# Context chunk 1 in a slot of its own, and all stages in one block

## What was changed

Context chunk 1 no longer shares raw buffer 0 with chunk 0. It gets a fourth buffer that lies in the space of `qlo`, and its load for the next pass is issued at the start of block 15, once all the pass's scores are made. The three blocks become one: `light_and_route` and `heavy` return programs for each engine, which follow those of the projection, with semaphore waits where the blocks' ends had been. The z loads, the transposes and the splits of the light stage's chunk 0 are put between the last tiles of the projection. The buffers of the later stages are laid out anew.

```diff
-RAW_SLOT = (0, 0, 1, 2, 0, 1)
+RAW_SLOT = (0, 3, 1, 2, 0, 1)
...
+        with ExitStack() as over_qlo:
+            raw_3 = sb("b_raw_3", [P, KT, CH], F32, over_qlo)
         qlo = sb("b_qlo", [P, HALF, N], F32R)
...
+                elif c == 1:
+
+                    if it:
+                        sp.wait_ge(scored, it * QK)
                 else:
 
-                    before = {0: -1, 1: 1, 4: 2, 5: 3}[c]
+                    before = {0: -1, 4: 1, 5: 3}[c]
...
+                    if j == BLOCKS - 1 and it < B * HALVES - 1:
+                        load_chunk(next_b, it + 1, 1)
                     sp.wait_ge(inverted, it * BLOCKS + j + 1)
                     sp.dma_start(r_row[j % 2].rearrange("(p t) -> p t", p=P),
                                  recip[:, j % 2, :]).then_inc(r_out[j % 2], 16)
-                    if j == BLOCKS - 1 and it < B * HALVES - 1:
-                        load_chunk(next_b, it + 1, 1)
...
             following.sp(sp)
+            light.sp(sp)
+            heavy.sp(sp)
```

The same two lines are added after `following` on each engine. In `project_out`:

```diff
     # SyncE
+            if c == LCHUNKS - 2:
+                light.sp(sp)
             store_z(c)
-        for u in range(2):
-            sp.wait_ge(z_stored[u], 16 * LCHUNKS // 2)
     # ScalarE, ahead of the statistics of the last chunk
+            if c == LCHUNKS - 1:
+                light.act(act)
             act.wait_ge(mean_done, c + 1)
     # VectorE, after each tile of x1; TensorE, after each tile of the product
+                if c == LCHUNKS - 1:
+                    light.dve(dve, t)
...
+                if c == LCHUNKS - 1:
+                    light.pe(pe, t)
```

More of the change, by code:

```diff
@@ L408, in attend_and_project @@
         w_loaded = sem("w_loaded")
-        raw_loaded = [sem(f"raw_loaded{n}") for n in range(3)]
+        raw_loaded = [sem(f"raw_loaded{n}") for n in range(4)]
         x_hi, x_lo = sem("x_hi"), sem("x_lo")
@@ L431, in attend_and_project @@
         PASSES = B * HALVES
+        projection = Projection(
+            *(ctx.enter_context(nc.semaphore("c_" + n)) for n in ("w_is_lo", "o_is_lo")),
+            [ctx.enter_context(nc.semaphore(f"c_z_stored{u}")) for u in range(2)],
+            *(ctx.enter_context(nc.semaphore("c_" + n)) for n in ("x1_done", "projected", "along_done", "scores_made")))
+        light, light_start, light_done = make_light(ctx, rest, light_ps, projection)
+        heavy = make_heavy(ctx, rest, heavy_ps, light_done)
         following = project_out(
@@ L719, in _ @@
                     pool.wait_ge(o_stored[s], it * 8 * 16 + 8 * 16)
+            light.pool(pool)
+            heavy.pool(pool)
         @block.scalar
@@ L819, in _ @@
             following.act(act)
+            light.act(act)
+            heavy.act(act)
         @block.vector
@@ L935, in _ @@
             following.dve(dve)
+            light.dve(dve)
+            heavy.dve(dve)
         @block.tensor
@@ L1075, in _ @@
             following.pe(pe)
-    return light_w, x1
+            light.pe(pe)
+            heavy.pe(pe)
 NT_B = N // P
@@ L1140, in by_token, with light_buffers @@
     return bass.IndirectOffsetOnAxis(slot[:, s, 0:1].bitcast(I32), 0)
-def light_and_route(nc, z_rows, x1, out, scores, score_row, slots, light_w, gamma, b1, b2, gamma_h, b1_h,
-                    w1_split, w2_split, weights, ranks, row, junk, slot, z, z_light, heavy_cols, w2_arrived, consts):
+def light_buffers(nc, stack):
+    cols = B * NT_B
+    sb = lambda name, shape, dt=F32: stack.enter_context(nc.sbuf_tensor("d_" + name, shape, dt))
+    g_hi, g_lo = sb("g_hi", [P, 2, ML, CH], F32R), sb("g_lo", [P, 2, ML, CH], F32R)
+    g = sb("g", [P, ML, CH])
+    routing = {n: sb(n, [cols, P]) for n in ("flat", "above", "e", "least")}
+    sb("beside", [P, 128])
+    small = {n: sb(n, shape, dt) for n, shape, dt in (
+        ("pick", [P, P], F32R), ("bias_row", [P, D], F32R), ("b2_in", [P, D], F32), ("gamma", [P, KT], F32),
+        ("b1", [P, ML], F32), ("chosen", [cols, P], F32), ("same", [cols, B, NT_B], F32),
+        ("apart", [cols, cols], F32), ("spread", [cols, cols], F32), ("own", [cols, cols], F32),
+        ("top1", [cols, 1], F32), ("top", [cols, 1], F32), ("part", [cols, 1], F32), ("level", [cols, 1], F32),
+        ("lg", [cols, 1], F32), ("base", [cols, 2], F32), ("one_minus", [P, cols], F32))}
+    return g, g_hi, g_lo, {**routing, **small}
@@ L1146, in light_and_route @@
+def light_and_route(nc, ctx, z_rows, out, scores, score_row, slots, gamma, b1, b2, gamma_h, b1_h,
+                    w1_split, w2_split, rest, ps, projection, consts):
     ident = consts["ident"]
     cols = B * NT_B
-    w1_hi, w1_lo, w2_hi, w2_lo = light_w
-    heavy_w1_hi, heavy_w1_lo, heavy_w2 = weights
-    heavy_gamma_col, heavy_b1_col = heavy_cols
+    x1, ranks, row, junk, slot, z = rest.x1, rest.ranks, rest.row, rest.junk, rest.slot, rest.z
+    w1_hi, w1_lo, w2_hi, w2_lo = rest.light_w
+    heavy_w1_hi, heavy_w1_lo, heavy_w2 = rest.w1_hi, rest.w1_lo, rest.w2_both
+    heavy_gamma_col, heavy_b1_col = rest.heavy_cols
@@ new lines, in light_and_route @@
+    z_hi, z_lo = rest.z_light
+    g, g_hi, g_lo, small = rest.light
+    (flat, above, e, least, pick, bias_row, b2_in, gamma_col, b1_col, chosen, same, apart, spread, own, top1, top,
+     part, level, lg, base, one_minus) = (small[n] for n in (
+        "flat", "above", "e", "least", "pick", "bias_row", "b2_in", "gamma", "b1", "chosen", "same", "apart",
+        "spread", "own", "top1", "top", "part", "level", "lg", "base", "one_minus"))
+    sem = lambda name: ctx.enter_context(nc.semaphore("d_" + name))
@@ new lines, in start_dve, with turn @@
+    def start_dve(dve, t):
+        for n in {1: (0, 1), 2: (2, 3)}.get(t, ()):
+            if n == 0:
+                dve.wait_ge(small_loaded, 32)
+                dve.wait_ge(projection.projected, (LCHUNKS - 1) * TILE)
+            turned_lo(dve, 0, n)
+    def turn(pe, c, n):
+        if c == LCHUNKS:
+            return
+        if n == 0:
+            pe.wait_ge(z_loaded[c % 2], 16 * (c // 2 + 1))
+        if c * KT + n >= 2:
+            pe.wait_ge(z_is_lo, c * KT + n - 1)
+        else:
+            pe.wait_ge(projection.x1_done, (LCHUNKS - 2) * TILE + n + 1)
+        for t in range(TILE):
+            last = pe.transpose(ps[:, TB + n % 2, t * P:(t + 1) * P], z[:, c % 2, t, n * P:(n + 1) * P],
+                                ident[:, :])
+        last.then_inc(turned, 1)
@@ new lines, in on_sp, with load_w2, load_w1, store_out @@
+    def on_sp(sp):
+        def load_w2(c):
+            sp.wait_ge(out_stored, 16 * (c + 1))
+            sp.dma_start(f32(heavy_w2[:, c].rearrange("p a m d -> p (a m d)")),
+                         w2_split[:, c].rearrange("p a m d -> p (a m d)")
+                         ).then_inc(w2_arrived if c < LCHUNKS - 1 else w2_last, 16)
+        def load_w1(n):
+            if n == KT:
+                sp.wait_ge(placed, 1)
+            to, k = (heavy_w1_hi, heavy_w1_lo)[n // KT], n % KT
+            sp.dma_start(f32(to[:, k, :]), w1_split[n // KT, :, k * FH:(k + 1) * FH]).then_inc(w1_arrived, 16)
+        def store_out(c):
+            sp.wait_ge(out_done, (c + 1) * TILE)
+            sp.dma_start(rows_of(out_rows, c), x1[:, c]).then_inc(out_stored, 16)
+        sp.wait_ge(projection.projected, LCHUNKS * TILE)
+        sp.wait_ge(projection.x1_done, LCHUNKS * TILE)
+        for c in range(LCHUNKS):
+            if c < LCHUNKS - 1:
+                load_w1(c if c < KT else c + 1)
+            if c + 2 < LCHUNKS:
+                load_z(sp, c + 2)
+            if c >= 3:
+                load_w2(c - 3)
+            if c >= 2:
+                store_out(c - 2)
+        load_w1(KT)
+        for c in range(LCHUNKS - 2, LCHUNKS):
+            load_w2(c - 1)
+            store_out(c)
+        load_w2(LCHUNKS - 1)
@@ new lines, in on_act, with hidden, exponent @@
+    def on_act(act):
+        def hidden(c, m):
+            act.wait_ge(mid_done, c * ML + m + 1)
+            if c:
+                act.wait_ge(g_is_lo, (c - 1) * ML + m + 1)
+            elif m == 0:
+                act.wait_ge(projection.along_done, LCHUNKS * TILE)
+            act.activation(g[:, m, :], ps[:, MB + m, :], ACT.Gelu, bias=b1_col[:, m:m + 1]).then_inc(g_done, 1)
+            act.wait_ge(g_done, c * ML + m + 1)
+            if c >= 2:
+                act.wait_ge(y_done, (c - 1) * TILE)
+            elif c == 0 and m == 0:
+                act.wait_ge(projection.z_stored[0], 16 * LCHUNKS // 2)
+            act.activation(g_hi[:, c % 2, m, :], g[:, m, :], ACT.Copy).then_inc(g_is_hi, 1)
+        def exponent(r):
+            act.wait_ge(lowered, r + 1)
+            act.activation(e[:, :], above[:, :], ACT.Exp).then_inc(exped, 1)
+        exponent(0)
+        act.wait_ge(b2_loaded, 32)
+        act.wait_ge(bias_made, 1)
+        act.activation(bias_row[0:1, :], b2_in[0:1, :], ACT.Copy).then_inc(bias_made, 1)
+        act.activation(bias_row[32:33, :], b2_in[32:33, :], ACT.Copy).then_inc(bias_made, 1)
+        for c in range(LCHUNKS):
+            hidden(c, 0)
```

(172 more changed lines are left out.)

996 lines of the change are left out of this document (400 added, 596 removed).

## The program it belongs to

```python
def attention(x, context, mask, Wq, Wkv, Wo):        # x: (4, 1024, 512), context: (4, 2048, 512)
    q = heads(x @ Wq); k, v = heads(context @ Wkv)
    attn = softmax(where(mask, q @ k.T * 64 ** -0.5, -inf))
    return merge(attn @ v) @ Wo

def ffn(x):                                          # light for all rows, heavy for 512 rows of each batch
    light_out = feedforward(x, gamma_l, w1_l, b1_l, w2_l, b2_l)      # hidden size 256
    scores = coor_descent(x @ routing_token, n_iters=50, k=576, eps=1.0)
    _, chosen = top_k(scores, 512)
    heavy_out = zeros.at[chosen].set(feedforward(x[chosen], ..._h))  # hidden size 2048
    return light_out + heavy_out

x = x + attention(layernorm(x), context, mask, Wq, Wkv, Wo)
x = x + ffn(layernorm(x))
```

## Baseline

| | before |
|---|---|
| median of 3 runs | 2589.52 us (2589.26 to 2589.92) |
| the profiled execution | 2588.58 us, span 2586.8 us |
| TensorE busy | 2475.1 us, 96% |
| VectorE busy | 2007.7 us, 78% |
| ScalarE busy | 1752.5 us, 68% |
| GpSimd busy | 717.2 us, 28% |
| granted TensorE clock, mean | 0.984 |

### One profiled run, no edit

The page is one execution under the profiler, slowest core; times in us unless marked ns, Lnnn a source line. Parts: engine busy times, 40 slices in busy tenths (PEclk is TensorE's granted clock), DMA queues, the critical chain, the costliest instruction groups (busy, mean ns, idle before and its releaser), DMA issues. The chain is left out here.

```text
span 2586.8 us, 43298 instructions
## 1 busy us (share of the span) xinstructions
PE 2475.1 (96%) x15584; PEld 2198.1 (85%) x15584; DVE 2007.7 (78%) x3842; ACT 1752.5 (68%) x3168; POOL 717.2 (28%) x951
## 2 busy tenths in 40 slices
PE   7999999999999999999999999999999688899998
PEld 7899899889988998898899889988997476688886
DVE  7898899889988987898899789988987585642232
ACT  6888688778877886888688778877886552111110
POOL 1254133303431441243143313422440013330110
PEclk9999999999999999999999999999999799899999
DMA  5123232313232213222132313131129456310110
GB/s 218 45 61 97 97 106 39 104 59 105 46 114 80 49 42 132 93 43 68 67 106 42 115 50 101 46 113 53 45 32 318 166 209 204 111 50 1 49 33 17
DMA packets 119324, 227.97 MB, mean 88 GB/s; under 512 B 33443, under 2 KB 43715, under 8 KB 115013
## 3 DMA queue, kind: packets, MB, share of 16 engines
q1 hardware_dynamic: 98980, 173.73, 22.2%
q0 software_dynamic: 20080, 51.45, 6.5%
q10 hardware_dynamic: 48, 0.02, 0.0%
HBM read 164.14 MB, written 61.00 MB: 87 GB/s over the span
## 5 line engine op out<-in xcount | busy, mean ns | idle before, releaser
L848 DVE TENSOR_TENSOR b_ptlo<-b_ps,b_pthi 128x512 fp32r<-128x512 f32 x1024 | 658.2, 683 | 102.0 <-ACT b_pthi L745 89.8
L745 ACT ACTIVATE b_pthi<-b_ps 128x512 fp32r<-128x512 f32 x1024 | 594.6, 596 | 147.3 <-PE b_ps L1008 114.5
L1008 PE MATMUL b_ps<-ident,b_probs 128*128 128x128 f32 x4096 | 593.6, 273 | 4.0 <-DVE b_ptlo L848 2.1
L1023 PE MATMUL b_ps<-b_pthi,b_vs 128*128 128x256 f32 x2048 | 590.1, 314 | 7.3 <-DVE b_ptlo L848 7.3
L734 ACT ACTIVATE b_probs<-b_probs,b_lowest 128x1024 f32<-128x1024 f32 x512 | 585.4, 1144 | 4.8 <-DVE b_lowest L835 4.6
L1023 PE MATMUL b_ps<-b_ptlo,b_vs 128*128 128x256 f32 x2048 | 526.5, 282 | 0.0
L1008 PEld LDWEIGHTS b_ps<-ident,b_probs 128*128 128x128 f32 x4096 | 475.3, 140 | 42.9 <-issue 6.9
L1023 PEld LDWEIGHTS b_ps<-b_pthi,b_vs 128*128 128x128 f32 x2048 | 388.1, 190 | 15.5 <-DVE b_ptlo L848 10.7
L1023 PEld LDWEIGHTS b_ps<-b_ptlo,b_vs 128*128 128x128 f32 x2048 | 392.1, 191 | 5.3
L835 DVE CUSTOM_DVE_ANT_0 b_probs<-b_ps,b_mask_add,b_lowest 128x1024 f32<-128x1024 f32 x256 | 327.6, 1280 | 30.6 <-DVE b_lowest L835 28.5
L988 PE MATMUL b_ps<-b_ks,b_qhi 128*128 128x512 f32 x1024 | 333.6, 407 | 8.2 <-DVE b_lowest L835 8.2
(11 more groups left out here) (182 smaller groups left out, 3718.1 us busy)
## 6 DMA issues: line engine op xcount, KB each, us to landing
b_raw<-ctxT SPq DMA_DIRECT2D x32, 1024.0 KB, 6.0
b_mask_in<-mask SPq DMA_DIRECT2D x64, 256.0 KB, 4.3
b_whi<-w_split SPq DMA_DIRECT2D x7, 1536.0 KB, 10.4
b_wlo<-w_split SPq DMA_DIRECT2D x7, 1536.0 KB, 15.2
w_split<-b_piece_hi POOLq DMA_DIRECT2D x76, 128.0 KB, 2.6
w_split<-b_piece POOLq DMA_DIRECT2D x76, 128.0 KB, 3.0
b_raw<-x SPq DMA_DIRECT2D x8, 1024.0 KB, 8.0
xnT<-b_raw SPq DMA_DIRECT2D x8, 1024.0 KB, 4.6
```

The costliest lines, as they stand in the source:

```text
L745: act.activation(pthi[:, g % RING, :], ps[:, TB + g % TBANKS, :], ACT.Copy).then_inc(pt_hi, 1)
L848: dve.tensor_tensor(ptlo[:, g % RING, :], ps[:, TB + g % TBANKS, :], f32(pthi[:, g % RING, :]), ALU.subtract).then_inc(pt_lo, 1)
L1008: last = pe.transpose(ps[:, TB + g % TBANKS, m * NB + nt * P:m * NB + (nt + 1) * P], probs[:, j % 2 * NT + nt, col:col + P], ident[:, :])
L1023: last = pe.matmul(ps[:, OB, 0:NB], vs[:, 2 * d + m, j % HALF, :], pt[:, v % RING, m * NB:(m + 1) * NB], start=(d == 0 and m == 0 and pt i ...
```

## Expected

TensorE was taken to bound the kernel, busy 2475 of 2587 us. Gains of 12 us (row-loading passes), 10 us (light's start) and 3.5 us (heavy's start) summed to 25.5 us, giving 2564 us, range 2556 to 2575 us.

## Timing with the edit

Change in run time: -0.76%.

| | before | after |
|---|---|---|
| median | 2589.72 us of 4 runs (2589.26 to 2590.92) | 2570.99 us of 4 runs (2566.89 to 2573.58) |
| ratio | | 0.9924 (95% interval 0.9909 to 0.994) |
| profiled execution | 2588.58 us, span 2586.8 us | 2573.58 us, span 2571.8 us |
| TensorE busy | 2475.1 us | 2467.5 us |
| VectorE busy | 2007.7 us | 1997.2 us |

The kernel is 18.7 us faster (15.5 to 23.6 by the interval). The profiled execution after is the slowest of its four, so the two traces show only 15.0 us of it.

What follows compares the result with a forecast made beforehand.

Steps and rivals of the forecast that it cites:

- The attention, 12 us forecast: Passes that load rows: earlier chunk 1 load ends TensorE's waits for the keys' lo split; waits plus clock, 12 us.
- 9 us of waits: Passes that load rows: of TensorE's three waits for the keys' lo split, 9.4 us in all, 9 us counted as gain.
- 3 us of lowered clock: Passes that load rows: matmuls slowed behind the waits, four in 2.05 us where 1.07 is usual; 3 us counted.
- The substep that was wrong is the landing: Passes that load rows: chunk 1 loads about 8 us earlier, so the rows land some 3 us sooner.
- The light stage's start, 10 us forecast: Last scores to first hidden products: products start near 2045.5 instead of 2056.28, 10.8 us sooner; 10 counted after cold clock.
- The chain from the last scores over the bias row to the first hidden product: Light stage's start: scores, routing's first step, exponent with table load, bias row; products about 6.5 us after the scores.
- the price of the transposes and splits of chunk 0: Projection's end: moved ahead of it, they delay the scores by about 2.8 us.
- The heavy stage's start, 3.5 us forecast: Before heavy: TensorE starts at 2206.70 behind the block's end, though the gather should have landed near 2203; 3.5 us.
- the landing: the last gather: Before heavy: the last gather, issued at 2199.26, should have landed near 2203.
- The strongest counter case: Not faster: z reloads and new waits inside light, with VectorE 80 to 90% busy, outweigh later gains; 2590 us.
- The other half of that case: Not faster: the early 1 MB load of chunk 1 delays the last block's reciprocal trips; part of the 2590 us case.

## Afterwards

### Why the prediction was right, and which of its steps were not

**Cause of the outcome.** Two parts of about equal weight make the 18.7 us. The slot and the earlier load of context chunk 1, alone, took 9.3 us off. The one block with its new layout, alone, took 11.0 us off, and by its trace some 7 of them lie at the light stage's start (counted behind a stretch in which the clock favoured the profile before), 2.0 at the heavy stage's start and 5.4 in faster heavy matmuls, against 1.6 given back in the tail and 1.2 in light. The forecast, 25.5 us and 2564 us, was on the right side and its range, up to 2575 us, held 2571 us. That is in part luck: it rests on 4 to 6 us of faster heavy matmuls that were not in its sum, and without them the time would have been 2575 to 2577 us (an estimate from the figures below).

**The attention, 12 us forecast.** 9.3 us by times with this part alone, an interval of 6 to 13. The size was near, but not its terms. The forecast counted 9 us of waits and 3 us of lowered clock; with this part alone the waits fell by 4.8 us, and 13.7 us at half clock behind them became 3.4, worth 5.1 us (an estimate, half of the stretch). That one error made up for much of the other is luck. The substep that was wrong is the landing: the rows of x were to land some 3 us sooner with chunk 1 out of the way, and then the wait of TensorE would be gone. They served VectorE 6.95 us after their issue instead of 7.96, 0.9 us sooner, and with the whole change 6.6 of the 9.4 us of waits stayed. Holding the two 1 MB loads behind the rows changed nothing that can be told from runs without the hold: waits of 4.7 us against 4.6. VectorE's order has a part in it: the keys' hi part was ready at 500.10 us, yet VectorE, waiting for the rows, made the lo split only behind their moments, from 505.06 us on. The other order was not tried.

The clock's share differs from run to run. In the five profiled kernels without the slot change, 14 of the 15 waits for the keys' lo split, 2.8 to 3.5 us long, were followed by 3.4 or 6.8 us at half clock. Of the five kernels with it, the changed kernel had such a stretch after all three waits (2.0, 2.9 and 1.8 us), two had one, and two had none; it ended the attention 4 to 7.5 us later than those four. Its profile, with a mean granted clock of 0.985 where its other three executions had 0.986 to 0.987, so shows less of the gain than the median.

**The light stage's start, 10 us forecast, 4.9 measured in the profiled pair, some 7 where the clock is alike.** This step failed. The chain from the last scores over the bias row to the first hidden product was right: 6.5 us forecast, 6.7 measured (2038.98 to 2045.70). Wrong was the price of the transposes and splits of chunk 0 that were put between the projection's last tiles. The forecast let them delay the scores by 2.8 us. From the projection's 101st matmul to the last scores it was 70.0 us in every profiled kernel without them in between, and 76.0 in the changed kernel: a delay of 6.0 us, in the main 2.1 us of transposes, 2.44 us of waiting for z from memory and 12 matmuls in 4.58 us at the lower clock behind that wait instead of 2.7. The projection as a whole took 97.9 us instead of 89.3, but the other 2.5 us lie in its first 100 matmuls, where a wait was 0.9 us longer and half clock followed it; the other four profiled kernels of three blocks had it too (26.7 to 27.9 us for these matmuls, 24.8 before), so it is no price of the change. From the 101st matmul to the first hidden product it was 90.2 us before, 82.8 after, and 81.2 in one block with the transposes moved back behind the projection. So the gain, 9 us, is the missing end of the block with its z load, and the earlier transposes and splits cost 1.6 us of it (up to 2.3 in the other kernels that have them): they took 4.5 us off the way behind the scores (6.7 instead of 11.2) and put 6.0 in front of them.

**The heavy stage's start, 3.5 us forecast, 0 measured in the profiled pair, 2.0 with one block alone.** The step that failed is the landing: the last gather, issued at 2199.26, was put near 2203, and it landed at 2205.04. So the end of the block kept TensorE (2206.70) 1.7 us from its rows, not 3.5. In the changed kernel TensorE started as soon as the last gather landed, but that gather was issued at 2190.09, 6.75 us after the light stage's last matmul instead of 5.5, and was used 6.1 us on, at 2196.18, so nothing was left of the 1.7. With the 1 MB store of the output held back, it was 3.6 us (2179.45 to 2183.03): the gathers were slow by company.

**Not in the sum: the heavy matmuls, 6.1 us.** The buffers were laid out anew, and the forecast priced no effect of that. The heavy stage took 356.1 us instead of 362.2. With 160 unused bytes ahead of the stage's own buffers as the only change to the kernel before, it took 355.6 us and the kernel 4.3 us less; with 32 bytes, or with other PSUM banks, it stayed at 362 to 363 us. The changed kernel was not run with its buffers moved back, so that it owes its pace to the same 160 bytes is argued from the equal place and the equal pace. **Also not in it: the tail.** It grew from 11.7 to 13.3 us in every kernel of one block; in the two profiles GpSimd's closing drain takes 7.1 us instead of 5.6. Why was not tried.

**The strongest counter case**, traffic and new waits inside the light stage, hardly came: light took 137.6 us as before (137.5), though by all profiles it is about 1 us longer in one block (136.8 to 138.7 us in five kernels, 135.9 to 137.5 in the five of three blocks). The other half of that case, an early load that delays the last block's reciprocals, did not come either: at the end of the pass ahead of the first of the waits, from the last store of reciprocals to the load that follows it took 5.3 us instead of 5.5.

### What to carry to other kernels

Work pulled ahead of a stage's end is worth only what it takes off the chain that starts the next stage; if it sits in front of that chain's head (here the scores), it can cost more than it saves. When a wait at a stage's border is to go, ask how long the transfer behind it takes among its neighbours, since a store without a deadline can nearly double it. Before crediting a stage with a gain, look whether a stretch at the lower clock fell into one of the two profiles and not the other. And a layout change is a change of time: compare the pace of the same matmuls before crediting a schedule.

### What the runs showed of the hardware

The pace of matmuls of 128x512 fp32r in the heavy stage hung on the place of the stage's own buffers in memory: 2.81 us for 12 with the gelu tiles (the hidden values, operands of the second product) 640 bytes past a multiple of 2048, 2.80 at 672, 2.72 at 800, at full granted clock in each. The hidden products between them changed less, 2.73, 2.76 and 2.72 us, and their own operands stand at 800 in all three kernels, as do the weights that the gelu tiles are multiplied with. Whether the equal place is the reason was not tried. The Trainium skill (SBUF — State Buffer, "SBUF: two separate sides") says of the engines' ports that "PE, ACT, and DVE's dedicated pair never wait on anyone". These runs do not tell whether another engine is part of it; they show that 160 bytes were worth 4.3 us.

The same attention program ended at 1935.6 us in one profile and at 1928.1 us in another. Much of the difference is whether a short wait of TensorE was followed by 3.4 us at half clock (1.2 GHz): a wait of 1.8 us was in the changed kernel, and a wait of 2.5 us was not in the one with its first transposes moved back. So a wait of 2 us may cost 2 us or nearly 4.
